# Eight loads of one input on two DMA queues in a graph-attention kernel

## The diff under test

The four even pieces of x are still issued by SyncE, and the four odd ones are now issued by ScalarE, ahead of its eight loads of parameters. The pieces, their places and their semaphores are the same.

```diff
         @block.sync
         def _(sp):
             XQ = NB // XL
-            for i in range(XL):
+            for i in range(0, XL, 2):
                 sp.dma_start(res[:, i * XQ:(i + 1) * XQ, :], x_rows[:, i * XQ:(i + 1) * XQ, :]).then_inc(x_loaded[i], 16)
...
         def _(act):
             col = lambda v: v.rearrange("(p o) -> p o", o=1)
             row = lambda v: v.rearrange("(o n) -> o n", o=1).to_broadcast([P, DH])
+            XQ = NB // XL
+            for i in range(1, XL, 2):
+                act.dma_start(res[:, i * XQ:(i + 1) * XQ, :], x_rows[:, i * XQ:(i + 1) * XQ, :]).then_inc(x_loaded[i], 16)
             for dst, src in ((gam, col(gamma)), (bet, col(beta)), (btc, col(bt)), (wt[:, :], Wt),
                              (w12[:, 0:DH], W1), (w12[:, DH:2 * DH], W2),
                              (b12[:, 0:DH], row(b1)), (b12[:, DH:2 * DH], row(b2))):
```

## What the kernel has to compute

```python
mean, var = jnp.mean(x, axis=0), jnp.var(x, axis=0)
Hn = (x - mean) * jax.lax.rsqrt(var + 1e-5) * gamma + beta
Hx = Hn @ Wt + bt
e = jax.nn.sigmoid(Hx @ Hx.T)                    # 8192 x 8192
Am = jnp.where(jnp.ceil(adj * 0.01) > 0, e, -9e15)
Am = Am.at[idx, idx].set(1.0)
Aw = jax.nn.softmax(Am, axis=1)
out1 = leaky_relu(Hn @ W1 + b1)                  # 64 columns
out2 = leaky_relu(Aw @ (Hn @ W2 + b2))           # 64 columns
y = x + jnp.concatenate([out1, out2], axis=-1)
out = layernorm(y, axis=-1)
```

## The kernel as it stood

| | |
|---|---|
| time, median of 3 runs (lowest to highest) | 1215.43 us (1214.15 to 1215.56) |
| the profiled execution: time, span | 1215.72 us, 1213.6 us |
| TensorE / VectorE / ScalarE / GpSimd busy | 92% / 88% / 77% / 39% |
| chain that ended last: share of TensorE | 81% |
| last copy of x to `xt` begins | 20.59 us after the start |

### Profiler output for the unedited kernel

How to read it: one execution, slowest core, us unless ns; L and a number is a source line. 1 busy time by engine, 2 the same in 40 slices (tenths; PEclk the granted TensorE clock), 3 DMA queues, 4 the chain that set the end, 5 groups by cost and what they waited for, 6 DMA issues and landing times.

```text
span 1213.6 us, 42252 instructions
## 1 busy us (share of the span) xinstructions
PE 1121.5 (92%) x18244; PEld 908.6 (75%) x18244; DVE 1063.2 (88%) x1051; ACT 930.9 (77%) x1361; POOL 478.6 (39%) x496
## 2 busy tenths in 40 slices
PE   5777747999999999999999999999999999999993
PEld 4454525888888888888888888888888888888882
DVE  4677747999999999999999999999999999999996
ACT  3766636888888888888888888888888888888881
POOL 0766632000180037007105405408135273666896
PEclk9999979999999999999999999999999999999997
DMA  7233354888888888888888888888888888888861
GB/s 214 71 105 105 105 206 134 255 260 257 251 269 261 249 268 259 252 270 249 262 266 250 263 264 252 266 258 257 266 255 269 257 261 258 270 249 267 268 186 36
DMA packets 147417, 279.74 MB, mean 230 GB/s; under 512 B 5472, under 2 KB 15328, under 8 KB 147232
## 3 DMA queue, kind: packets, MB, share of 16 engines
q1 hardware_dynamic: 145040, 273.43, 74.9%
q0 software_dynamic: 1040, 3.41, 0.7%
q10 hardware_dynamic: 1152, 0.20, 0.1%
HBM read 272.83 MB, written 4.19 MB: 228 GB/s over the span
## 4 chain that ended last, share of the span: by engine, by line
PE 81%; DVE 1%; issue 0%; POOL 0%; POOLq 0%; ACTq 0%; ACT 0%; DVEq 0%
PE pt_ps L652 18%; PE adj_t L617 9%; PE sc L596 8%; PE sc L597 8%; PE sc L595 8%; PE acc_i L624 5%; PE acc_j L624 5%; PE acc_i L625 5%; PE acc_j L625 5%; PE acc_i L623 5%; PE acc_j L623 5%; DVE p_i L451 0%; DVE res L551 0%; DVE f_b L540 0%; POOL f_b L312 0%
## 5 line engine op out<-in xcount | busy, mean ns | idle before, releaser
L444 DVE TENSOR_TENSOR f_b<-f_b 128x1024 f16<-128x1024 f32 x272 | 395.9, 1455 | 2.4 <-ACT f_b L358 2.4
L369 ACT COPY p_t<-pt_ps 128x512 f32<-128x512 f32 x480 | 257.7, 589 | 153.3 <-PE pt_ps L652 153.3
L348 ACT ACTIVATE tanh_b<-sc 128x512 f32<-128x512 f32 x544 | 324.6, 597 | 53.9 <-PE sc L597 37.9
L451 DVE SCALAR_TENSOR_TENSOR p_i<-adj_t,f_b 128x1024 f32<-128x1024 bf16 x272 | 330.0, 1213 | 0.0
L358 ACT ACTIVATE f_b<-tanh_b,cols 128x1024 f32<-128x1024 f32 x272 | 313.6, 1153 | 8.9
L467 DVE SCALAR_TENSOR_TENSOR p_j<-ring,f_b 128x1024 f32<-128x1024 f32 x240 | 296.4, 1235 | 0.0
L652 PE MATMUL pt_ps<-ident_f,p_j 128*128 128x128 f32 x1920 | 256.6, 277 | 0.0
L281 POOL TENSOR_TENSOR rden<-acc_s,minus_one 128x4 f32<-128x4 f32 x13 | 14.8, 1135 | 596.5 <-DVE acc_s L483 596.5
L624 PE MATMUL acc_i<-g,p_i 128*128 128x64 f16 x2176 | 229.0, 195 | 0.0
L623 PE MATMUL acc_i<-g,p_i 128*128 128x65 f16 x2176 | 228.5, 193 | 0.0
L625 PE MATMUL acc_i<-g,p_i 128*128 128x65 f16 x2176 | 227.8, 193 | 0.0
(11 more groups left out here) (86 smaller groups left out, 1550.7 us busy)
## 6 DMA issues: line engine op xcount, KB each, us to landing
ring<-in_adj_dram SPq DMA_DIRECT2D x256, 1024.0 KB, 5.5
res<-in_x_dram SPq DMA_DIRECT2D x8, 512.0 KB, 7.5
out_dram<-res POOLq DMA_DIRECT2D x13, 256.0 KB, 4.5
out_dram<-res SPq DMA_DIRECT2D x1, 768.0 KB, 4.1
wt<-in_L_gnn_Wt_dram ACTq DMA_DIRECT2D x1, 64.0 KB, 5.9
w<-in_L_gnn_W_dram ACTq DMA_DIRECT2D x2, 32.0 KB, 6.2
b<-in_L_gnn_b_dram ACTq DMA_DIRECT2D x2, 32.0 KB, 6.4
cols<-in_L_gnn_gamma_dram ACTq DMA_DIRECT2D x1, 0.5 KB, 2.8
```

What stands on the lines that cost most here:

```text
L348: nc.scalar.activation(tanh_b[:, u % 2, h * GW:(h + 1) * GW], sc[(2 * u + h) % NSC][:, :], ACT.Tanh, scale=0.5 / (HS * HS)).then_inc(tanh_ ...
L444: tt(f.bitcast(F16)[:, 0::2], f, f.bitcast(BF16)[:, 1::2], ALU.subtract).then_inc(split_done, 1)
L451: stt(out=p_i[:, u % 2, :], in0=adj_t[:, :], scalar=0.0, in1=f_b[:, u % NF, :], op0=ALU.is_gt, op1=ALU.mult).then_inc(masked_i, 1)
```

## Forecast, written ahead of the run

The prediction took the chain of the first 25 us, on which all later work hangs, as the bound; little gain from x, used-up copy slack and parameters 0 to 3 us late were together taken as +1.9 us: 1217.3 us, range 1214.2 to 1221.5.

## Timing with the edit

Change in run time: +0.53%.

The changed kernel took 1222.03 us (median of six runs, 1219.89 to 1223.93) against 1215.48 us before (1214.15 to 1216.46), a ratio of 1.0053 with a 95% interval of 1.0040 to 1.0066. It is slower by about 6.5 us. The profiled execution took 1220.24 us with a span of 1218.2 us.

The account below looks back on a forecast made before the run.

Parts of the forecast that it names:

- The chain of the start: First 25 us: last x lands, transpose, copy, statistics, parameters first used at 23.65 us; a shift reaches the end one for one.
- Two queues only interleave one stream: Loads of x: 4.19 MB take 14 us whoever issues them; last piece at about the same moment, at best 2 us sooner.
- Four issues of x take 5.63 us on ScalarE: Start of ScalarE: four x issues, 5.63 us, stand ahead of the parameter issues and the table load.
- The parameter issues and the table load behind them take what they took before: ScalarE's start: they ended at 6.5 us before; with 5.6 us of x issues added, the first copy comes at about 12.1 us.
- Sixteen copies take 9.4 us once they begin: ScalarE's copies of x: sixteen of 0.59 us take 9.4, the last ending at 21.5 us instead of 21.2.
- The parameters may land up to 3 us late behind x and adj: Parameter loads: queued behind 2 MB of x and sharing engines with adj, they may land 0 to 3 us after 23.65.
- If the two queues' issues slow each other: Slower case at the start: the copies begin near 19 us, time near 1222 us; slower by over 0.2% had chance 0.40.
- The strongest way to faster: Start: x visibly faster, ScalarE's issues well under 5.6 us, chain 3 us sooner, 1212.5 us; faster by over 0.2% had 0.10.

## Afterwards

### Why the prediction was wrong

The main cause of the 6.5 us: ScalarE was held in its own DMA issues until 16.02 us, its first copy of x out of PSUM came at 17.35 us instead of 6.67, and the parameters, which are used after the last copy, were first used at 29.46 us instead of 23.65, 5.81 us late. With the split of x kept and only the parameter loads moved from ScalarE to SyncE the kernel took 1214.20 us (0.9987 of before, 0.9977 to 0.9997). With no load moved and ScalarE merely made to wait for the sixth piece of x it took 1221.58 us, close to the 1222.03 us of the changed kernel (1.0050 and 1.0053 of before). The first takes the loss away without undoing the split, the second makes it without the split.

- *The chain of the start (x lands, transpose, copy, statistics, parameters) is handed on to the end one for one.* Right in the main, with a fifth lost on the way: 5.81 us at the first use of the parameters became 5.25 at the first block off the diagonal and 4.6 at the end of the profiled span. With all eight pieces of x on ScalarE, 14.2 us at the first use became 14.0 at the end of the span.
- *Two queues only interleave one stream, so the last piece lands at about the same moment.* Right: it landed at 19.86 us against 19.3 before, at the same 290 GB/s, though adj now ran beside it; with adj issued from 13.58 us on, TensorE's last wait for x was at 17.19 us against 19.41. The Trainium skill, "DMA: Bandwidth & Descriptors", section "Issuing engines are not separate DMA queues", says that DMAs started by different engines run on the same 16 DMA engines and interleave; the trace agrees: from 4.5 to 6.6 us the two queues moved 0.34 and 0.28 MB side by side, 296 GB/s together, no more than one queue moved before. It adds that starting them from several engines saves only the issuing time, "which is usually small relative to the DMA itself". Here the measurement differs: ScalarE's twelve issues lasted 15.3 us (0.73 to 16.02) beside a stream of x of some 19 us.
- *Four issues of x take 5.63 us on ScalarE.* Nearly right: 6.84 us, 1.2 more.
- *The parameter issues and the table load behind them take what they took before, so the first copy comes at 12.1 us, and the time by which the copies can start late without harm is just used up.* This is the step that failed. The eight parameter issues took from 0.73 to 5.2 us before, 4.5 us; behind four pieces of x they took from 7.60 to 16.02, that is 8.4 us, of which the 512 bytes of gamma alone took 3.53 (0.44 before). With the 1.2 us that the four issues of x took beyond the forecast, this makes the first copy 5.2 us later than forecast. The error was to take an issue as a price of the load that is issued; in these runs it also contained a wait that came from the loads ahead of it on its queue. The prediction had the evidence and read it as a fixed cost: on SyncE before, the first load of x took 0.43 us to issue, the fourth 2.77, and the median of the eight was 1.69, near the pace at which the pieces landed.
- *Sixteen copies take 9.4 us once they begin.* Nearly right: 17.35 to 26.32 us is 9.0.
- *The parameters may land up to 3 us late behind x and adj.* This term of the sum was worth nothing. In the changed kernel the last of them, a bias load, was issued at 14.93 us and landed 8.7 us later, at 23.6, while the copies made the first use come at 29.46.
- *If the two queues' issues slow each other, the time is near 1222 us.* That this came close is luck, as the reason was another. Four issues took 5.85 us on SyncE and 6.84 on ScalarE side by side, against 5.63 alone, 0.2 and 1.2 us longer. The hold went with the queue's own loads: with all of x on SyncE's queue the parameters were issued on ScalarE's in 4.5 us, and behind four pieces of x gamma was held on SyncE's queue too, for 3.20 us.
- *The strongest way to faster: x flows faster and ScalarE is free early.* A part of it exists. With the split kept and the parameter loads on SyncE, and with only two pieces of x on ScalarE, ScalarE's issues ended near 7.5 us, the parameters were used at 22.61 and 22.48 us, about 1 us sooner than in the kernel before, and the kernels took 1214.20 and 1214.13 us against 1215.66. A likely source, which no run isolates, is the first 6 us, which the forecast left out: 1.09 and 1.10 MB had moved by then in these two, against 0.69 in the kernel before and 0.87 in the one made to wait, whose loads are the same. The 0.2 to 0.4 MB between them are 0.7 to 1.4 us of stream at 290 GB/s, an estimate. The Trainium skill, "Perfetto Trace Analysis", section "DMA Optimizations", says that balancing DMAs over the engines that can issue them may help where descriptor generation is the bottleneck, that is, where the issuing engine looks busy and not the transfer itself. The traces agree in so far as the DMA engines were busy at nine tenths from about 6 us on in the kernel before, and little was to be had: 1.5 us.

The measured 6.5 us are more than the 4.6 of the profiled pair. Three of the six runs of the changed kernel, the profiled one among them, had a mean granted clock of 0.983 to 0.985 and took 1219.89, 1220.24 and 1221.61 us; the other three, at 0.978 to 0.981, took 1222.45 to 1223.93. The delay of the start gives about the first group. No trace of the second group is on record; what a run of another late kernel lost at such a clock is told in the last section. The low clock went with late copies: 0.981 or less came in 5 of the 10 runs of the changed kernel and of the one in which ScalarE was made to wait, and in 4 of 39 runs of the kernel before and of the two kernels in which ScalarE was free early. By what path a late start brings it about is not shown.

### What to carry to other kernels

In these runs a DMA issue was not only the price of its own load: 512 bytes took 0.44 us to issue with nothing ahead on the queue and 3.53 us behind four loads of 512 KB, and ScalarE computed nothing until its last issue had ended. Before loads are moved to a second queue, ask what the engine that issues there has to do next, and read from the trace how long the third and fourth issue in a row took, not the first; ask too which small loads would stand behind the large ones. If the loads must be split, give the engine that computes few enough of them that it is free when its first data are ready (two of eight pieces here), and put whatever can wait on the engine that only issues.

### What the runs showed of the hardware that was not expected

**A load of 512 bytes took 3.53 us to issue.** This is gamma, the first of the parameters, behind four pieces of x on ScalarE's queue. Some of the holds ended when earlier loads on the same queue landed. The DMA view of the changed kernel, issues that overlap 0.8 to 2 us, gives median times from issue to landing:

```profile
res<-in_x_dram SPq DMA_DIRECT2D x3, 512.0 KB, 8.8
res<-in_x_dram ACTq DMA_DIRECT2D x2, 512.0 KB, 8.0
```

ScalarE's first load of x landed 6.1 us after its issue at 0.73, thus at 6.8 us, so its second landed 9.9 us after its issue near 1.24 (the mean of 6.1 and 9.9 is 8.0), at 11.1 us. The issue of the fourth ended at 7.57 us and that of the fifth, gamma, at 11.13. On SyncE the second load, issued near 1.2 us, landed at about 10.0, and the issue of the fifth, the first of adj, ended there: 3.38 us after it began at 6.63. So these issues ended when the load three places ahead had landed, or up to 0.8 us after it. This is no general rule. The sixth issues ended sooner: at 11.62 us on ScalarE (beta) and 11.79 on SyncE (the second of adj), while the third loads, issued at 2.00 and 1.85 us, took 12.7 and 11.8 us and landed near 14.7 and 13.7. With only two pieces of x on ScalarE gamma was held for 2.13 us, before any piece had landed; behind all eight it was held for 1.70. What fills up (loads, packets or bytes) was not tried.

**A later stage added some 3 us in one profiled run.** Between the diagonal blocks and the others TensorE waits 15.1 to 15.5 us for a burst of adj in the profile of every kernel, and the granted clock falls to 0.50 (the level of 1.2 GHz). When it rises again differs. Busy time by stretch (us; then PE, PEld, DVE, ACT, POOL busy, granted clock, DMA share, GB/s), first of the changed kernel:

```profile
180.00:185.00 5.00, 0.00 (x0) 0.00 (x0) 0.00 (x0) 0.00 (x0) 0.00 (x0) 0.50 1.05 409
185.00:190.00 5.00, 3.85 (x37) 2.38 (x38) 0.00 (x0) 1.09 (x2) 0.00 (x0) 0.59 0.41 159
190.00:195.00 5.00, 3.35 (x54) 2.42 (x51) 4.75 (x5) 3.00 (x5) 2.16 (x3) 1.00 0.26 50
```

then of the kernel in which ScalarE was only made to wait:

```profile
185.00:190.00 5.00, 4.61 (x36) 2.96 (x37) 0.00 (x0) 1.54 (x3) 0.00 (x0) 0.50 0.26 101
190.00:195.00 5.00, 3.35 (x20) 1.81 (x18) 4.66 (x5) 1.40 (x2) 2.02 (x3) 0.50 0.18 27
195.00:200.00 5.00, 4.91 (x64) 3.65 (x62) 0.61 (x2) 3.10 (x5) 0.92 (x2) 0.71 0.52 183
```

In the first the wait ended at 186.15 us and the clock was back at 1.00 from 190 us on; in the second it ended at 185.39 and the clock still stood at 0.50 up to 195 us. From the first block off the diagonal to the third pair it took 33.96 us (168.26 to 202.22) in the second, 30.38 (168.93 to 199.31) in the first and 31.07 in the kernel before. That profiled execution of the kernel made to wait lasted 1222.88 us at a mean clock of 0.981; two others of the same kernel, at 0.985, took 1220.20 and 1220.28. A low mean clock does not always come from this stage: the profile with all eight pieces on ScalarE, at 0.979, has 30.93 us there. What decides when the clock rises was not tried.
